# First expert stage of a two-layer sequence model: how the routing weights reach the rows of the hidden units

### What is the reference?

```python
def _L0_ffn_ref(x, router_w, router_b, w1, b1, w2, b2, sw1, sb1, sw2, sb2):
    E, K, H = (64, 8, 32)
    xf = x.reshape(-1, d_)
    probs = jax.nn.softmax(xf @ router_w + router_b, axis=-1)
    tw, ti = jax.lax.top_k(probs, K)
    tw = tw / jnp.sum(tw, axis=-1, keepdims=True)
    def body(acc, p):
        W1, B1, W2, B2, e = p
        h = jax.nn.silu(xf @ W1 + B1) @ W2 + B2
        cw = jnp.sum(jnp.where(ti == e, tw, 0.0), axis=-1)
        return (acc + cw[:, None] * h, None)
    routed, _ = jax.lax.scan(body, jnp.zeros_like(xf), (w1, b1, w2, b2, jnp.arange(w1.shape[0])))
    def shared_mlp(W1, B1, W2, B2):
        return jax.nn.silu(xf @ W1 + B1) @ W2 + B2
    shared = jnp.sum(jax.vmap(shared_mlp)(sw1, sb1, sw2, sb2), axis=0)
    return (routed + shared).reshape(b_, s_, d_)
```

### What was edited?

For groups 1 to 3 the product L840 is left out. While the turned weights are copied out of PSUM, DVE also copies the unrounded 64 rows of each of these groups to SBUF (`cw_rows`); SyncE stores them to DRAM, waits for all three stores, and then fetches, for each of the 48 steps, 4 rows of 512 tokens, each 32 times over, into one of 8 buffers of 128 x 512. DVE multiplies by that buffer and not by the PSUM bank. Group 0 keeps its product. For this the turned block holds the full weight in place of its high half; the high half is made when it is copied to `cw_halves`.

```diff
--- before.py
+++ after.py
@@ -730,6 +730,10 @@
         cw2 = place_half(2176, NT, 2, E1)
         best = place(4224, NT, 8)
         rowv = place(4352, 2, NT)
+        cw = cw2[:, :, 0].bitcast(f32)
+        cw_high = place_half(0, NT, E1)
+        cw_rows = place(0, T)[0:E1]
+        cw_dram = nc.dram_tensor("expert_weights", (E1, T), f32, kind="Internal").ap()
         cw_halves = place_half(6400, T)
         hid = [place(8448 + CH * n, CH) for n in range(3)]
         hidw = [place(9984 + CH * n, CH) for n in range(3)]
@@ -748,6 +752,8 @@
         W0 += 2 * CH * NCH
         h_halves = [[place_half(W0 + CH * (2 * n + a), CH) for a in range(2)] for n in range(3)]
         sel1_raw = place(W0, KB1, 128)
+        NWB = 8
+        spread_w = [place(2304 + CH * n, CH) for n in range(NWB)]
         m1_w1, m1_b1 = wts["m1_w1"], wts["m1_b1"]
         w1_plain = m1_w1[:, :].rearrange("p (a b) -> p a b", b=128)
         shared = list(range(KB1, NB1))
@@ -770,6 +776,8 @@
         dense_up, dense_silu, dense_down, dense_added = (
             sem(n) for n in ("dense_up", "dense_silu", "dense_down", "dense_added"))
         late_in, sel_in, sel_cast, down_done = (sem(n) for n in ("late_in", "sel_in", "sel_cast", "down_done"))
+        cw_copied, cw_out = sem("cw_copied"), sem("cw_out")
+        spread_in = [sem(f"spread_in{n}") for n in range(NWB)]
 
         def sp_moe1(sp):
             names = [n for n in wts]
@@ -778,6 +786,15 @@
             sp.wait_ge(y_ready, NG)
             sp.dma_start(sel1_raw, dram["sel1"].rearrange("p (a b) -> p a b", b=128)).then_inc(sel_in, 16)
             sp.dma_start(m1_w2, dram["m1_w2"].rearrange("p (a b) -> p a b", b=128)).then_inc(late_in, 16)
+            for c in range(1, NCH):
+                sp.wait_ge(cw_copied, c)
+                sp.dma_start(cw_dram[:, tok(c)], cw_rows[:, tok(c)]).then_inc(cw_out, 16)
+            sp.wait_ge(cw_out, 16 * (NCH - 1))
+            for r, (c, kb) in enumerate(steps1[KB1:]):
+                if r >= NWB:
+                    sp.wait_ge(scaled, KB1 + r - NWB + 1)
+                sp.dma_start(spread_w[r % NWB],
+                             spread(cw_dram[4 * kb:4 * kb + 4, tok(c)], 1, 32)).then_inc(spread_in[r % NWB], 16)
 
         def pe_moe1(pe):
             pe.wait_ge(m1_in, 16 * len(wts))
@@ -835,10 +852,11 @@
                     pe.wait_ge(sel_cast, 1)
                 if n == 2:
                     pe.wait_ge(dense_added, NCH)
-                if n >= 3:
-                    pe.wait_ge(scaled, n - 2)
-                pe.matmul(bank[spread_bank[n % 3]][:, :], sel1[:, kb, :], cw_halves[:, tok(c)],
-                          start=True, stop=True).then_inc(spread_ready, 1)
+                if n < KB1:
+                    if n >= 3:
+                        pe.wait_ge(scaled, n - 2)
+                    pe.matmul(bank[spread_bank[n % 3]][:, :], sel1[:, kb, :], cw_halves[:, tok(c)],
+                              start=True, stop=True).then_inc(spread_ready, 1)
 
             def down(n):
                 c, kb = steps1[n]
@@ -964,12 +982,14 @@
             link(dve, dve.tensor_reduce(rowv[:, 0], top, AX.X, ADD))
             dve.reciprocal(rowv[:, 1], rowv[:, 0])
             link(dve, dve.tensor_tensor(kept, logits, kept, SUB))
-            link(dve, dve.tensor_tensor(kept, kept, spread(rowv[:, 1], 2, E1), MUL))
-            link(dve, dve.tensor_copy(cw2[:, :, 0], kept))
-            dve.tensor_tensor(cw2[:, :, 1], kept, cw2[:, :, 0].bitcast(f32), SUB).then_inc(cw_ready, 1)
+            link(dve, dve.tensor_tensor(cw, kept, spread(rowv[:, 1], 2, E1), MUL))
+            link(dve, dve.tensor_copy(cw_high, cw))
+            dve.tensor_tensor(cw2[:, :, 1], cw, cw_high.bitcast(f32), SUB).then_inc(cw_ready, 1)
             dense_add(1)
             for g in range(NCH):
                 dve.wait_ge(cwt_ready, g + 1)
+                if g:
+                    dve.tensor_copy(cw_rows[:, tok(g)], bank[4 + g % 2][0:E1, :]).then_inc(cw_copied, 1)
                 dve.tensor_copy(cw_halves[:, tok(g)], bank[4 + g % 2][:, :]).then_inc(cwt_split, 1)
             dense_add(2)
             dense_add(3)
@@ -983,11 +1003,16 @@
             for n in range(N + 5):
                 if n < N:
                     dve.wait_ge(silu_done, n + 1)
-                    dve.wait_ge(spread_ready, n + 1)
+                    if n < KB1:
+                        dve.wait_ge(spread_ready, n + 1)
+                        w = bank[spread_bank[n % 3]][:, :]
+                    else:
+                        m = n - KB1
+                        dve.wait_ge(spread_in[m % NWB], 16 * (m // NWB + 1))
+                        w = spread_w[m % NWB]
                     if n >= 3:
                         dve.wait_ge(split_done, n - 2)
-                    dve.tensor_tensor(hidw[n % 3], hid[(n + 1) % 3], bank[spread_bank[n % 3]][:, :], MUL)\
-                        .then_inc(scaled, 1)
+                    dve.tensor_tensor(hidw[n % 3], hid[(n + 1) % 3], w, MUL).then_inc(scaled, 1)
                 if 1 <= n <= N:
                     low_half(dve, n - 1)
                 if n - 5 in last_of:
```

### What does the profiler show before the change?

How to read it: one execution, slowest core, us unless ns; L and a number is a source line. 1 busy time by engine, 2 the same in 40 slices (tenths; PEclk the granted TensorE clock), 3 DMA queues, 4 the chain that set the end, 5 groups by cost and what they waited for, 6 DMA issues and landing times.

```text
span 780.0 us, 11945 instructions
## 1 busy us (share of the span) xinstructions
PE 615.0 (79%) x4588; PEld 335.5 (43%) x4588; DVE 493.3 (63%) x959; ACT 407.4 (52%) x562; POOL 118.1 (15%) x131
## 2 busy tenths in 40 slices
PE   3978996799999997848999899637699856059890
PEld 1436784446888872222222222113333225047770
DVE  8999999865878777684523743166715646005765
ACT  4720112554777778258999899722466615013340
POOL 0100000840000003030000000011200000733654
PEclk9988998999999998877999999967699956569995
DMA  5008003000000006045200000000562000262531
GB/s 189 0 3 157 15 5 123 0 0 1 1 0 1 1 2 264 0 161 189 82 1 1 29 28 1 18 11 11 178 203 68 28 28 0 71 215 66 173 105 34
DMA packets 32635, 48.04 MB, mean 62 GB/s; under 512 B 13628, under 2 KB 18748, under 8 KB 31772
## 3 DMA queue, kind: packets, MB, share of 16 engines
q1 hardware_dynamic: 28948, 36.39, 14.7%
q0 software_dynamic: 3632, 10.90, 4.2%
HBM read 34.74 MB, written 10.34 MB: 58 GB/s over the span
## 4 chain that ended last, share of the span: by engine, by line
PE 51%; DVE 25%; issue 7%; ACT 7%; DMA 4%; POOL 3%; SPq 3%; POOLq 0%; ACTq 0%; DVEq 0%
PE banks L1342 7%; PE banks L1323 6%; ACT work L1375 4%; PE banks L1505 4%; PE banks L239 4%; PE banks L240 4%; PE banks L241 4%; DVE work L311 3%; PE banks L1515 3%; PE banks L1319 2%; DVE work L310 2%; PE banks L809 2%; POOL x_sorted L1594 2%; PE banks L840 2%; SPq L1124 2%
## 5 line engine op out<-in xcount | busy, mean ns | idle before, releaser
L1375 ACT ACTIVATE work<-banks 128x1024 f32<-128x1024 f32 (+2 forms) x192 | 173.4, 952 | 35.2 <-PE banks L1323 34.0
L1323 PE MATMUL banks<-half 32*128 32x512 f32 (+2 forms) x384 | 89.5, 490 | 14.6 <-POOL half L1068 6.7
L1342 PE MATMUL banks<-work,arena 128*32 128x512 f32 (+2 forms) x768 | 97.2, 579 | 2.6 <-DVE work L1412 2.1
L1323 PEld LDWEIGHTS banks<-half 32*128 32x128 f32 x384 | 35.7, 186 | 110.8 <-ACT work L1375 83.4
L1412 DVE TENSOR_TENSOR work<-work,cst 128x1024 f32<-128x1024 f32 x32 | 38.2, 1222 | 65.5 <-ACT work L1375 65.5
L926 ACT ACTIVATE arena<-banks,w_m_b 128x512 f32<-128x512 f32 x64 | 44.1, 689 | 29.5 <-PE banks L241 29.5
L989 DVE TENSOR_TENSOR arena<-arena,banks 128x512 f32<-128x512 f32 x64 | 43.9, 688 | 18.9 <-ACT arena L926 18.5
L1385 DVE COPY arena<-banks 128x512 f32<-128x512 f32 (+2 forms) x40 | 23.3, 584 | 47.4 <-PE banks L1342 47.4
L239 PE MATMUL banks<-half 128*128 128x512 f32 x128 | 52.3, 408 | 1.3 <-DVE half L902 1.3
L240 PE MATMUL banks<-half 128*128 128x512 f32 x128 | 49.9, 390 | 0.0
L241 PE MATMUL banks<-half 128*128 128x512 f32 x128 | 49.9, 390 | 0.0
(11 more groups left out here) (273 smaller groups left out, 1191.9 us busy)
## 6 DMA issues: line engine op xcount, KB each, us to landing
half<-q_parts SPq DMA_DIRECT2D x32, 256.0 KB, 3.9
q_parts<-half SPq DMA_DIRECT2D x16, 256.0 KB, 4.2
arena<-arena SPq DMA_DIRECT2D x64, 64.0 KB, 2.1
arena<-in_rope SPq DMA_DIRECT2D x2, 1536.0 KB, 8.2
half<-k_parts SPq DMA_DIRECT2D x16, 128.0 KB, 2.9
x_sorted<-in_empty SPq DMA_DIRECT2D x1, 1950.0 KB, 14.0
arena<-x_sorted SPq DMA_DIRECT2D x15, 130.0 KB, 3.8
w_m_w<-in_m_w SPq DMA_DIRECT2D x1, 1280.0 KB, 5.5
```

The source lines that it names most:

```text
L1323: ins = pe.matmul(bank[kv][:, 0:4 * w].rearrange("p (h q) -> p h q", h=4), k_rows[n][r, b, k0:k0 + 128], q_rows[r, b, :, q0:q0 + w], start ...
L1342: ins = pe.matmul(bank[4 + o % 2][32 * kv:32 * kv + 32, 0:4 * w], vt[n][:, tile, kv, :], p[:, kv % 2 * CH:kv % 2 * CH + 4 * w], start=(kt ...
L1375: act.activation(p, two[hp][:, :, 0:4 * w], ACT.Exp, scale=HD ** -0.5).then_inc(exp_done, 1)
```

### How fast was the old version?

| | us |
|---|---|
| median of 3 runs | 784.84 |
| lowest and highest | 782.79, 785.94 |
| the profiled execution, its own time | 781.83 |
| its span | 780.0 |

### What happened to the run time?

The kernel now needs 4.0% more time.

The changed kernel takes 815.9 us (815.38 to 816.44) against 785.02 us for the kernel before in the same comparison: a ratio of 1.0398, 95% interval 1.0374 to 1.0421. It is 31 us slower, where 9 us faster had been forecast.

What follows compares the result with a forecast made beforehand. The prediction took PE to bound groups 1 to 3: -11.0 us for products left out, +1.3 for copies of rows, +0.5 for ends of groups, -9.2 in all, giving 775.6 us, range 771.5 to 781.0.

Steps and rivals of the forecast that it cites:

- the time of a fetch: Groups 1 to 3: a 256 KB fetch would occupy the 16 engines for about 0.8 us, under the 1.36 us step.
- The way to the other side: Fetches reading the same 4 rows 32 times land slower than steps use them: 2.5 us each, kernel about 801 us; slower 0.06.
- PE bounds the stage: In groups 1 to 3 PE is the limit, busy 83.39 of 84 us; the new step would be 1.36 us.
- 48 products are worth about 11 us: Groups 1 to 3: leaving out 48 L840 products of 0.23 us each on PE saves 11.0 us, nearly all coming back.
- the 0.5 us allowed for the ends of groups: At the ends of groups DVE has a third operation and small reserve; 0.5 us was added for this.
- DVE and ACT follow at 1.36 us: Groups 1 to 3: DVE needs about 1.22 us a step, its multiply no slower from SBUF; ACT was busy 61.14 of 84 us.
- The copies of rows: Three added DVE copies just ahead of the stage, two wholly on the path, cost about 1.3 us.
- The store and the wait for it: The store, with the first eight fetches, has the 16 steps of group 0, some 25 us, to land in.
- The sum: Whole kernel: -11.0 + 1.3 + 0.5 = -9.2 us, giving 775.6 us.

### Why was the prediction wrong?

**The main cause.** The fetch of 4 rows, each 32 times over, has 4 as the outermost size of its source (4 rows x 32 copies x 512 numbers), and about 4 of the 16 DMA engines carry it: they are busy 26.1%, slice after slice, and each fetch has 4 short packets beside its 128 of 2 KB. With an outermost size of 8 it has 8 of them, with 16 and 128 it has 16. A fetch of 256 KB then takes 2.60 us at 100 GB/s, and since each step needs one, the steps of groups 1 to 3 follow at 2.60 us in place of 1.59. The stage took 141.3 us in place of 108.4. With the same bytes fetched from 16 stored rows, each 8 times over, the stage took 98.3 us and the kernel 775.25 us, against 783.18 us before on the same chip; with 8 stored rows, each 16 times over, the kernel took 773.64 us; with 4 as the outermost size but nearly every row different, the kernel was as slow as the changed one, 818.91 us; with one row read 128 times over and an outermost size of 128 it took 774.56 us. The last two are one run each.

The Trainium skill, page "DMA: Bandwidth & Descriptors", section "Why a DMA increments its semaphore by 16 and not by 1", says that a DMA is spread over the largest number of engines, 16 at most, that divides the slowest size above 1 of both its source and its destination; for 4 and 128 that is 4, and for 8 and 128 it is 8. The traces agree with that rule: 26.1% of 16 engines is 4.2 in the changed kernel, and with 8 stored rows the share from 225 to 265 us is 51.6%, which is 8.3.

**The step that failed: the time of a fetch.** The prediction took the engine time of 256 KB from the mean of the whole hardware queue in the kernel before, and divided it by 16 engines: 0.8 us, well under a step of 1.36 us. The engine time, 0.8 x 16 or about 13 us for a fetch, was nearly right. In the changed kernel 60 us held 2932 / 128 = 22.9 fetches and 0.261 x 16 x 60 = 251 us of engine time, which makes 10.9 us for a fetch. Over 16 engines that would be 0.68 us; over 4 it is 2.7 us, and 2.60 was measured. Wrong was the divisor, and the shape of the source, 4 x 32 x 512 in the diff, was there to be read.

**The way to the other side**, fetches that land slower than the steps use them, had been named with nearly the right duration, 2.5 us a fetch. That was luck: no row gave the figure, the reason behind it (readings of the same rows) was wrong, and a slower kernel had a chance of only 0.06. Its time, 801 us, was short as well. It set 40 fetches against the whole 84 us of groups 1 to 3. But the first eight buffers are full from about 209 us on and the next fetch waits until step 17 of the stage, the first with fetched rows, has been multiplied at 212.9 us, so the DMA queue stands idle there: the 40 fetches ran from about 214 to 320.5 us, after which the last products and the end of the group ran to 326.

**That PE bounds the stage, and that 48 products are worth about 11 us, held** once the fetches were fast: with 16 stored rows for a fetch PE was busy 60.00 of 60 us, the step was 1.36 us, and the stage was 10.1 us shorter than before. The 48 products at 0.23 us less the 0.5 us allowed for the ends of groups had made 10.5. In the changed kernel none of this could be seen, since PE waited.

**That DVE and ACT follow at 1.36 us held.** The multiply with both operands in SBUF took 0.69 us, as it had with one in PSUM, and with fast fetches its steps came 1.36 us apart.

**The copies of rows: 1.3 us forecast, 1.2 us measured**, from the first cast of weights to the first spreading product 4.32 us in place of 3.08. The store and the wait for it cost nothing: SyncE waited 1.8 us, with some 25 us of group 0 still to go, and the first eight fetches were in by about 209 us, ahead of their first use at 212.2.

**The sum.** The forecast was 9.2 us less than before. The kernel with 16 stored rows measured 7.9 us less (interval 6.2 to 10.1 us, from 783.18 times one less the ratio), and the one with 8 stored rows 9.5. Within these intervals all of the miss was one term, the fetch.

### What carries over to other kernels?

Write out the sizes of both sides of a DMA before its time is put in a sum: a replicated source such as 4 rows x 32 copies can leave three quarters of the DMA engines unused, and a few stored copies that bring the outermost size to 8 or 16 give half or all of them back. Here 8 engines were only just enough: 1.48 us for a fetch against 1.42 us for a step on the average, the ends of groups included, with buffers fetched ahead to cover the difference. A flat DMA share near a quarter or a half of the engines, slice after slice, while others wait, is the sign of it. Compare the rate of the one transfer that a step needs with the step that is hoped for, not the mean of the queue.

### What did the runs show beyond this?

- What a fetch costs in engine time grew with the engines at work, and again with 128 readings of one row. A fetch of 256 KB kept engines for 10.9 us in all in the changed kernel (4 engines, each row read 32 times), and for the same 10.9 us with nearly distinct rows, so that 32 readings cost nothing there. It was 12.4 us with 8 engines and 16 readings, 14.6 us with 16 engines and 8 readings, and 22.9 us with 16 engines and 128 readings of a single row. Between the last two the number of engines is the same. How much the fuller engines add by themselves wasn't separated, and the last figure is from one run. 22.9 us over 16 engines is 1.43 us, about the 1.42 us at which the steps follow on the average, the ends of groups included: the engines had no reserve left (97.1% busy from 225 to 265 us), and a faster step would have met them.
- At the end of the stage of the changed kernel the granted clock fell. PE had been busy 67 of 95 us at clock 1.00 throughout, and then, in the windows view:

```profile
316.00:322.00 6.00, 2.79 (x8) 1.31 (x6) 3.40 (x6) 2.15 (x4) 0.00 (x0) 0.84 0.15 59
322.00:328.00 6.00, 5.60 (x11) 3.43 (x12) 1.73 (x4) 1.60 (x2) 0.93 (x1) 0.59 0.01 3
```

  The products of L239 to L241 came 0.43 us apart there, in place of 0.23, which is the lower of the clock's two levels, 1.2 GHz. The waits of PE ahead of it were the longest of the stage (2.03 us, up to 320.16). Over the last 6 products and the bias pair this is some 2 us of the 32.9.
